# Four-head attention layers of a graph network: the own-row multiply moved from GpSimd to VectorE, with a new order of steps

## The chip, the cores and the metric

One Trainium2 chip, one of its cores. The time is the device time of one execution of the whole program in microseconds (us); the median of three runs is given. The engines work through their own instruction queues in order and wait for each other on semaphores: TensorE (PE, weight loads as PEld), VectorE (DVE), ScalarE (ACT), GpSimd (POOL) and SyncE (SP, which here only issues DMA transfers).

## What is computed

The input is a graph of 50,000 nodes with 128 features and 25,000 edges sorted by destination. Four graph layers follow each other, each with a residual and a layer norm; the last one holds three attention convolutions, and the first two of those are what this document is about:

```python
xp = (x @ W).reshape(n, H, C)                    # H = 4 heads, C = 32
e = leaky_relu(a_src[src] + a_dst[dst], 0.2)     # edges and one loop per node
m = segment_max(e, dst);  ex = exp(e - m[dst])
s = segment_sum(ex, dst); alpha = ex / s[dst]
out = segment_sum(xp[src] * alpha[:, :, None], dst)
h = relu(out.reshape(n, H * C) + b)
```

Every node also has a loop to itself, so a row of `out` is the sum of the gathered rows of its edges and of its own row, each times a weight per head.

## The kernel before, in words

Nodes without incoming edges are done in a dense pass. The edges are padded to 25,088 slots, 49 chunks of 512 (four tiles of 128), and these go through eight layers one after the other, with a barrier of all engines between layers: `first`, `gat2_0` to `gat2_2`, `mean`, `gat4_0`, `gat4_1` and `heads`. The change concerns `gat4_0` and `gat4_1`. All 24 ring buffers of 128 x 512 floats lie in one SBUF array; `gat4_0` uses 14 of them for gathered rows (G), 3 for own rows (H), and `gat4_1` 15 and 3.

Chunks are taken in groups of 7, since the softmax over a group's scores is done as one chain of small operations. The steps per chunk, by the names that the text uses:

- `ga` (GpSimd, line 1043): four indirect DMA gathers, one for each tile, of the rows of the source nodes from a table in HBM. It waits for `ct` of the chunk 14 (15) earlier, which frees the buffer.
- `sp` (VectorE, L1054): the spread scan of the state, SBUF to SBUF.
- `pr` (TensorE, L363) transposes the gathered rows, `ea` (ScalarE, L1684) moves them out of PSUM, `sc` (TensorE, L1345) makes the scores. In `gat4_0` also `ot`, `oe`, `os`: transpose, eviction (L1688) and store of the own state.
- `ld` (SyncE, L1613): the load of the chunk's own rows from the table into an H buffer. It waits until the store of the chunk three earlier has landed, which used the same buffer.
- `mg` (VectorE, L1717): gathered rows times edge weights, 128x512, in place, both inputs in SBUF. It waits for `pr` and for the end of the group's chain (`fo`).
- `mh` (GpSimd, L1636): loaded own rows times loop weights, in place, same shape. It waits for `fo` and for the load.
- `ct` (TensorE, L368): transposes both scaled buffers and adds them in PSUM; waits for `mg`, `mh` and the combine scan two chunks back.
- `cs` (VectorE, L1496): the combine scan, the segment sum along the chunk, read from PSUM.
- `rl` (ScalarE, L1693) adds the bias and takes the relu, `rw` (TensorE, L374 in `gat4_0`, L363 in `gat4_1`) forms the rows for the next layer, `re` (ScalarE, L1696) moves them into the same H buffer, `st` (SyncE, L1031) stores them. `ps` (VectorE, L1501) puts the state back.

The chain of a group is `ev m1 mrow m2 mcol m3 ex s1 srow s2 scol s3 fin fo`, on ScalarE (`ev`, `ex`, `fo`), VectorE (`m`, `s`) and TensorE (the rest).

The order of the work on each queue is written out beforehand: `ORDER` (from line 142) gives each layer a period, the offset of the chain's end and, for each step, an engine and an offset; `turns_of` (line 120) adds chunk number times period and sorts by the sum. The numbers have no other effect than this order: an engine takes the next step when its semaphores allow it. Before the change the order of `gat4_0` in the middle of a layer is on GpSimd `ga35 mh24 ga36 mh25`, on VectorE `cs21 sp33 mg22 ps20 cs22`, and on TensorE `ct21 sc31 pr32 ot33 rw21 ct22`; in `gat4_1` on VectorE `cs21 mg22 sp33 ps21 cs22` and on TensorE `ct21 sc31 pr32 rw21 ct22`. After group 6's last `sc` come 10 more `ct` with no gathers and no scores beside them.

Of the kernel before, what the change touches and what calls it, by code (L numbers as in the profile page):

```python
# [8 lines left out]
ALU = mybir.AluOpType  # L9
# [8 lines left out]
GC = 7  # L18
# [28 lines left out]
def chunk_at(layer, i):  # L47
    return ECH - 1 - i if layer in BACKWARD else i
# [71 lines left out]
def turns_of(period, chain_end, score_steps, chain_steps, combine_steps):  # L120
# [10 lines left out]
    for q, (lo, hi) in enumerate(GROUPS):  # L131
# [34 lines left out]
        "no:act:298 xt:pe:280 xe:act:348 pw:pe:310 re:act:385 st:sp:404",  # L166
        "",
        ""),
    "gat4_0": (64, 338,
        "ga:pool:-40 sp:dve:-36 pr:pe:52 ea:act:78 sc:pe:88 ot:pe:-11 oe:act:60 os:sp:73",  # L170
        "ev:act:140 m1:dve:135 mrow:pe:145 m2:dve:153 mcol:pe:168 m3:dve:176 ex:act:215 s1:dve:192 srow:pe:214 "
        "s2:dve:216 scol:pe:242 s3:dve:244 fin:pe:276 fo:act:296",
        "ld:sp:-87 mh:pool:-47 mg:dve:-43 ct:pe:-2 cs:dve:-8 rl:act:26 rw:pe:39 ps:dve:105 re:act:77 st:sp:59"),
    "gat4_1": (64, 330,
        "ga:pool:114 sp:dve:10 pr:pe:67 ea:act:94 sc:pe:108",
        "ev:act:153 m1:dve:152 mrow:pe:155 m2:dve:152 mcol:pe:163 m3:dve:176 ex:act:203 s1:dve:202 srow:pe:230 "
        "s2:dve:212 scol:pe:257 s3:dve:246 fin:pe:299 fo:act:309",
        "ld:sp:-166 mh:pool:130 mg:dve:-26 ct:pe:13 cs:dve:16 rl:act:44 rw:pe:70 ps:dve:68 re:act:105 st:sp:-29"),
    "heads": (120, 345,
        "ga:pool:-205 sp:dve:-33 pr:pe:32 ea:dve:80 sc:pe:119 rt:pe:148 ra:act:208",  # L180
        "ev:act:161 m1:dve:165 mrow:pe:196 m2:dve:193 mcol:pe:216 m3:dve:196 ex:act:209 s1:dve:226 srow:pe:262 "
# [8 lines left out]
def build(nc, a, out, dbg):  # L190
    ctx = ExitStack()
    with ctx:
# [63 lines left out]
        st = sb("st", [P, DL, TILES, 6])  # L256
# [17 lines left out]
        asc_ = [sb(f"asc{i}", [P, P]) for i in range(2)]  # L274
# [15 lines left out]
        S = {}  # L290
# [14 lines left out]
        def chain_wait(eng, layer, q, name):  # L305
            if q < 0:
                return
            turn = SOFT.index(layer) * NG + q
            for s, steps in ((CV, V_STEPS), (CT, T_STEPS), (CA, A_STEPS)):
                if name in steps:  # L310
                    eng.wait_ge(s, turn * len(steps) + steps.index(name) + 1)
# [46 lines left out]
        def settle(eng, s):  # L358
            eng.sem_inc(s, 1)  # L359
# [630 lines left out]
        def buf(layer, kind, n):  # L990
            at, size = BUFS[layer][kind]
            return ring[at + n % size]
# [46 lines left out]
        def gather_rows(pool, layer, i, into):  # L1039
            number, col = SOURCE[layer]  # L1040
            for j in range(TILES):
                t = chunk_at(layer, i) * TILES + j
                pool.indirect_dma_start(rows(into)[:, j, :], None, table[number],  # L1043
                                        bass.IndirectOffsetOnAxis(ap=grow[:, t, col:col + 1], axis=0))\
                    .then_inc(gathered.sem(layer, i), 16)
# [286 lines left out]
        def weight_heads(w, layer, i):  # L1332
            q, l = i // GC, chunk_at(layer, i) % GC
            four = w[q % 2][:, :].rearrange("p (h l t) -> p t h l", t=TILES, h=HEADS)[:, :, :, l]
            return four.unsqueeze(3).to_broadcast([P, TILES, HEADS, P // HEADS])

        def by_head(b):
            return b.rearrange("p (t h f) -> p t h f", t=TILES, h=HEADS)
# [284 lines left out]

        def gat4_pool(pool, layer):
            def step(name, i):
                if name == "ga":
                    pool.wait_ge(S["ct"].sem, S["ct"].done(layer, i - G_SIZE[layer]))
                    settle(pool, s_dsc)
                    gather_rows(pool, layer, i, buf(layer, "G", i))
                else:  # L1630
                    chain_wait(pool, layer, i // GC, "fo")
                    settle(pool, s_dsc)
                    pool.wait_ge(loaded_own.sem(layer, i), loaded_own.landed(layer, i))
                    settle(pool, s_dsc)
                    b = buf(layer, "H", i)
                    nc.gpsimd.tensor_tensor(by_head(b), by_head(b), weight_heads(asc_, layer, i), ALU.mult).then_inc(S["mh"].sem, 1)  # L1636
            take_turns("pool", layer, step)

        def gat4_tensor(pe, layer):
# [64 lines left out]
        def gat4_vector(dve, layer):  # L1704
            v = nc.vector
            score_columns(dve, GAT4.index(layer) + 1)

            def step(name, i):
                if name in V_NAMES:
                    chain_vector(dve, layer, name, i)  # L1710
                elif name == "sp":
                    spread(dve, layer, i)
                elif name == "mg":
                    chain_wait(dve, layer, i // GC, "fo")
                    dve.wait_ge(S["pr"].sem, S["pr"].done(layer, i))
                    b = buf(layer, "G", i)
                    v.tensor_tensor(by_head(b), by_head(b), weight_heads(alc, layer, i), ALU.mult).then_inc(S["mg"].sem, 1)  # L1717
                elif name == "cs":
                    dve.wait_ge(S["rl"].sem, S["rl"].done(layer, i - 2))
                    combine_scan(dve, layer, i)  # L1720
                else:
                    put_state(dve, layer, i)
            take_turns("dve", layer, step)
# [216 lines left out]
```

## Time and profile before

| | before |
|---|---|
| median of 3 runs | 4891.25 us (4890.15 to 4905.48) |
| the profiled execution | 4891.62 us, its span 4889.8 us |
| busy over the span | PE 84%, DVE 73%, ACT 58%, POOL 55% |
| `gat4_0` and `gat4_1` | from about 3529 to 4314 us |
| `mh`: POOL L1636, 98 instructions | 108.9 us busy, mean 1112 ns |
| `re`: ACT L1696, 98 evictions | 58.3 us busy, mean 595 ns |
| `mg`: DVE L1717, 98 instructions | 71.4 us busy, mean 729 ns |

How to read it: the shares of the whole span are means over ten stages with different limits, so they say little about these two layers. Their own windows and timelines do. A busy TensorE isn't TensorE at its peak, since the matmuls overlap; the granted clock (PEclk) is a share of 2.4 GHz. "Idle before" is the time in which an engine had nothing running just ahead of an instruction, and what follows the arrow is what released it, where the trace shows it; "issue" means that it shows nothing.

### The profile page before, as it was taken

To read this page: it belongs to the slowest core of one execution; us is meant where nothing else is said; L and a number is where in the kernel's file an instruction comes from. 1 tells how busy PE (TensorE), PEld (TensorE's weight loads), DVE (VectorE), ACT (ScalarE), POOL (GpSimd) and SP (SyncE) were. 2 spreads that over 40 slices of the span, in tenths; PEclk is the share of its full clock that TensorE was granted. 3 is DMA by queue.
4 is the path that set the end of the run, shared out by engine and by line. 5 is a ranking of instruction groups with operands and counts; after the bars stand their busy time and mean duration, and the time that the engine had idled before them with its cause. 6 is when DMAs were issued, how large, how long until landed. Compare 5 with 4: busy or idle time off the path is not lost. (4 is left out here: it accounts for less than half of the span.)

```text
span 4889.8 us, 93505 instructions
## 1 busy us (share of the span) xinstructions
PE 4104.1 (84%) x29228; PEld 3488.7 (71%) x29228; DVE 3565.6 (73%) x10831; ACT 2816.0 (58%) x6796; POOL 2708.0 (55%) x2558
## 2 busy tenths in 40 slices
PE   2699999999999889899789779858788778869997
PEld 1588888888888556577567656647677767769996
DVE  6688888888888444477568569957657647759997
ACT  0466666666666455467647659967633313237776
POOL 0577777777200000276377366537688568647774
PEclk7899999999999899999899899969999879879999
DMA  2455567777544233355424335533345424322221
GB/s 67 162 165 171 171 212 251 258 250 251 200 171 157 87 98 91 89 135 152 117 78 123 103 93 140 143 85 100 91 132 146 128 73 119 109 62 72 69 72 51
DMA packets 688409, 640.71 MB, mean 131 GB/s; under 512 B 78183, under 2 KB 533306, under 8 KB 686977
## 3 DMA queue, kind: packets, MB, share of 16 engines
q1 hardware_dynamic: 604816, 483.69, 31.2%
q0 software_dynamic: 83184, 152.34, 11.9%
q8 instruction: 163, 2.67, 0.2%
q14 instruction: 246, 2.01, 0.1%
HBM read 274.06 MB, written 364.47 MB: 131 GB/s over the span
## 5 line engine op out<-in xcount | busy, mean ns | idle before, releaser
L1043 POOL DMA_INDIRECT work<-table,grow x1372 | 1548.4, 1129 | 1571.9 <-SPq L353 1055.6
L363 PE MATMUL bank<-ident,work 128*128 128x128 f32 x7128 | 1010.5, 281 | 314.0 <-ACT work L1576 54.0
L363 PEld LDWEIGHTS bank<-ident,work 128*128 128x128 f32 x7128 | 825.3, 145 | 405.3 <-issue 111.3
L900 ACT ACTIVATE work<-bank 128x512 f32<-128x512 f32 x1000 | 571.0, 595 | 280.1 <-PE bank L363 162.8
L374 PEld LDWEIGHTS bank<-gS,work 128*128 128x128 f32 x3576 | 466.4, 201 | 136.6 <-ACT work L898 52.2
L374 PE MATMUL bank<-gS,work 128*128 128x128 f32 x3576 | 512.7, 289 | 55.0 <-ACT work L898 30.1
L368 PEld LDWEIGHTS bank<-ident,work 128*128 128x128 f32 x2548 | 326.9, 154 | 237.6 <-issue 214.3
L1496 DVE TENSOR_TENSOR_SCAN work<-same,work,bank 128x512 f32<-128x512 uint8 x258 | 328.9, 1275 | 207.0 <-PE bank L368 166.2
L368 PE MATMUL bank<-ident,work 128*128 128x128 f32 x2548 | 380.3, 296 | 100.9 <-issue 91.4
L793 POOL DMA_INDIRECT work<-in_x,work x392 | 385.4, 983 | 123.6 <-issue 109.7
L955 DVE TENSOR_SCALAR work<-work,mv,rs 128x128 f32<-128x128 f32 x1600 | 452.5, 357 | 1.8
L1054 DVE TENSOR_TENSOR_SCAN work<-same,work 128x512 f32<-128x512 uint8 x343 | 435.8, 1270 | 5.0 <-SPq L353 4.1
L374 PE MATMUL bank<-V,work 128*128 128x128 f32 x2384 | 347.2, 290 | 37.4 <-ACT work L1693 17.0
L940 DVE BATCH_NORM_STATS2 st<-work 128x6 f32<-128x128 f32 x1600 | 339.8, 273 | 16.3 <-issue 14.7
L374 PEld LDWEIGHTS bank<-V,work 128*128 128x128 f32 x2384 | 299.2, 197 | 72.3 <-ACT work L900 30.9
L1517 DVE SCALAR_TENSOR_TENSOR work<-work 128x512 f32<-128x512 f32 x294 | 198.6, 675 | 201.0 <-ACT work L1454 194.3
L930 DVE TENSOR_TENSOR work<-bank,work 128x512 f32<-128x512 f32 x300 | 203.9, 680 | 190.5 <-PE bank L384 122.5
L776 POOL DMA_INDIRECT node_row<-work x196 | 194.2, 991 | 210.5 <-DVEq L353 146.2
L1083 ACT ACTIVATE work<-work,neg_mean,rs 128x128 f32<-128x128 f32 x588 | 241.4, 482 | 63.2 <-DVE neg_mean L1073 63.1
L384 PEld LDWEIGHTS bank<-seg,work 128*128 128x128 f32 x1992 | 270.5, 197 | 9.5
L384 PE MATMUL bank<-seg,work 128*128 128x128 f32 x1992 | 271.6, 281 | 0.0
L1743 POOL DMA_INDIRECT out<-work,first_row x196 | 198.9, 1015 | 98.6 <-issue 53.6
(324 smaller groups left out, 8496.5 us busy)
## 6 DMA issues: line engine op xcount, KB each, us to landing
table<-work SPq DMA_DIRECT2D x1043, 256.0 KB, 2.6
work<-table SPq DMA_DIRECT2D x245, 256.0 KB
work<-own SPq DMA_DIRECT2D x147, 256.0 KB, 2.8
work<-in_x SPq DMA_DIRECT2D x105, 256.0 KB
out<-work SPq DMA_DIRECT2D x100, 256.0 KB
own<-work SPq DMA_DIRECT2D x98, 256.0 KB
work<-table,grow POOLq DMA_INDIRECT x1372, 2.9
work<-in_dst_all SPq DMA_DIRECT2D x8, 1568.5 KB, 7.1
```

The source lines that it names most:

```text
L363: ins = nc.tensor.transpose(dst[:, j * P:(j + 1) * P], src[:, j * P:(j + 1) * P], ident[:, :])
L368: ins = nc.tensor.matmul(dst[:, j * P:(j + 1) * P], src[:, j * P:(j + 1) * P], ident[:, :], start=first and j == 0, stop=last and j == TIL ...
L374: ins = nc.tensor.matmul(dst[:, j * P:(j + 1) * P], src[:, j * P:(j + 1) * P], mat[:, :], start=True, stop=True)
L384: ins = nc.tensor.matmul(dst[:, j * P:(j + 1) * P], src[:, j * P:(j + 1) * P], mat[:, :], start=False, stop=stop and j == TILES - 1)
L793: pool.indirect_dma_start(rows(xring[n])[:, j, :], None, a["x"], bass.IndirectOffsetOnAxis(ap=cols[:, t:t + 1], axis=0)).then_inc(s_xg[n], 16)
L900: ins = nc.scalar.activation(d[buf][l], bank[l][:, :], ACT.Copy)
L940: ins = v.bn_stats(st[:, l, j, :], y[:, j * P:(j + 1) * P])
L955: ins = v.tensor_scalar(d[normed[n]][l][:, j * P:(j + 1) * P], y[:, j * P:(j + 1) * P], mv[:, l, j, 0:1], rs[:, l, j:j + 1], ALU.subtract, ...
L1043: pool.indirect_dma_start(rows(into)[:, j, :], None, table[number], bass.IndirectOffsetOnAxis(ap=grow[:, t, col:col + 1], axis=0))\
L1054: nc.vector.tensor_tensor_scan(piece, same_as_before(layer, i), piece, start, ALU.mult, ALU.add).then_inc(S["sp"].sem, 1)
L1083: ins = nc.scalar.activation(to[:, j * P:(j + 1) * P], src[:, j * P:(j + 1) * P], ACT.Identity, bias=neg_mean[:, n, j:j + 1], scale=rs[:, ...
L1496: v.tensor_tensor_scan(along(layer, into), same_as_before(layer, i), along(layer, bank[4 + i % 2][:, :]), start, ALU.mult, ALU.add).then_i ...
```

## The change

`mh` is taken out of GpSimd's program and put into VectorE's, with the same two waits (end of the chain, load landed) and the same operation, so 98 multiplies of 128x512 change engine; GpSimd keeps only the gathers. The two layers' entries in `ORDER` are new: other periods and offsets.

```diff
-    "gat4_0": (64, 338,
-        "ga:pool:-40 sp:dve:-36 pr:pe:52 ea:act:78 sc:pe:88 ot:pe:-11 oe:act:60 os:sp:73",
-        "ev:act:140 m1:dve:135 mrow:pe:145 m2:dve:153 mcol:pe:168 m3:dve:176 ex:act:215 s1:dve:192 srow:pe:214 "
-        "s2:dve:216 scol:pe:242 s3:dve:244 fin:pe:276 fo:act:296",
-        "ld:sp:-87 mh:pool:-47 mg:dve:-43 ct:pe:-2 cs:dve:-8 rl:act:26 rw:pe:39 ps:dve:105 re:act:77 st:sp:59"),
-    "gat4_1": (64, 330,
-        "ga:pool:114 sp:dve:10 pr:pe:67 ea:act:94 sc:pe:108",
-        "ev:act:153 m1:dve:152 mrow:pe:155 m2:dve:152 mcol:pe:163 m3:dve:176 ex:act:203 s1:dve:202 srow:pe:230 "
-        "s2:dve:212 scol:pe:257 s3:dve:246 fin:pe:299 fo:act:309",
-        "ld:sp:-166 mh:pool:130 mg:dve:-26 ct:pe:13 cs:dve:16 rl:act:44 rw:pe:70 ps:dve:68 re:act:105 st:sp:-29"),
+    "gat4_0": (60, 338,
+        "ga:pool:37 sp:dve:-2 pr:pe:77 ea:act:113 sc:pe:134 ot:pe:36 oe:act:77 os:sp:37",
+        "ev:act:168 m1:dve:146 mrow:pe:151 m2:dve:150 mcol:pe:187 m3:dve:171 ex:act:206 s1:dve:180 srow:pe:208 "
+        "s2:dve:207 scol:pe:216 s3:dve:258 fin:pe:306 fo:act:330",
+        "ld:sp:-93 mh:dve:-47 mg:dve:-63 ct:pe:-18 cs:dve:-8 rl:act:68 rw:pe:50 ps:dve:105 re:act:97 st:sp:28"),
+    "gat4_1": (66, 330,
+        "ga:pool:404 sp:dve:-9 pr:pe:63 ea:act:82 sc:pe:113",
+        "ev:act:137 m1:dve:153 mrow:pe:169 m2:dve:163 mcol:pe:173 m3:dve:175 ex:act:196 s1:dve:198 srow:pe:229 "
+        "s2:dve:236 scol:pe:245 s3:dve:251 fin:pe:284 fo:act:308",
+        "ld:sp:-145 mh:dve:-33 mg:dve:-20 ct:pe:13 cs:dve:28 rl:act:61 rw:pe:67 ps:dve:84 re:act:97 st:sp:1"),
...
         def gat4_pool(pool, layer):
             def step(name, i):
-                if name == "ga":
-                    pool.wait_ge(S["ct"].sem, S["ct"].done(layer, i - G_SIZE[layer]))
-                    settle(pool, s_dsc)
-                    gather_rows(pool, layer, i, buf(layer, "G", i))
-                else:
-                    chain_wait(pool, layer, i // GC, "fo")
-                    settle(pool, s_dsc)
-                    pool.wait_ge(loaded_own.sem(layer, i), loaded_own.landed(layer, i))
-                    settle(pool, s_dsc)
-                    b = buf(layer, "H", i)
-                    nc.gpsimd.tensor_tensor(by_head(b), by_head(b), weight_heads(asc_, layer, i), ALU.mult).then_inc(S["mh"].sem, 1)
+                pool.wait_ge(S["ct"].sem, S["ct"].done(layer, i - G_SIZE[layer]))
+                settle(pool, s_dsc)
+                gather_rows(pool, layer, i, buf(layer, "G", i))
             take_turns("pool", layer, step)
...
+                elif name == "mh":
+                    chain_wait(dve, layer, i // GC, "fo")
+                    dve.wait_ge(loaded_own.sem(layer, i), loaded_own.landed(layer, i))
+                    b = buf(layer, "H", i)
+                    v.tensor_tensor(by_head(b), by_head(b), weight_heads(asc_, layer, i), ALU.mult).then_inc(S["mh"].sem, 1)
```

Sorted out by `turns_of`, the middle of a layer becomes: `gat4_0` on VectorE `cs21 mg22 mh22 sp33 ps20 cs22`, on TensorE `ct21 rw20 ot32 sc31 pr32 ct22`, on SyncE `ld21 st19 os31 ld22` (before `ld21 os30 st19 ld22`); `gat4_1` on VectorE `cs21 mh22 mg22 sp33 ps21 cs22`, on TensorE and SyncE as before. In the chunks with a chain, `gat4_0` has on VectorE `m1 cs m2 mg m3 mh sp s1 ps s2 cs`, and `gat4_1` `m1 cs m2 mh m3 mg sp s1 ps cs mh s2 mg s3`.

## Rows read from the trace of the kernel before

**Rows 1.** Windows, a group of each layer: us, PE, PEld, DVE, ACT, POOL busy, PEclk.

```profile
3690.60:3741.20 50.60, 41.64 (x359) 39.72 (x358) 36.91 (x55) 18.33 (x38) 42.97 (x36) 1.00 0.51 147
4098.00:4146.00 48.00, 39.29 (x303) 37.20 (x303) 37.10 (x54) 14.32 (x30) 40.13 (x35) 0.89 0.41 116
```

**Rows 2.** Timeline of POOL, one plain chunk of `gat4_0`: start, duration, instruction, idle before.

```profile
3709.43 0.94 POOL L1043 DMA_INDIRECT work<-table,grow  x1 [0.31 <-issue]
3710.68 1.82 POOL L1043 DMA_INDIRECT work<-table,grow  x1 [0.30 <-issue]
3712.80 0.95 POOL L1043 DMA_INDIRECT work<-table,grow  x1 [0.30 <-issue]
3713.77 1.08 POOL L1636 TENSOR_TENSOR work<-work,asc 128x512 f32<-128x512 f32 x1
3715.01 0.98 POOL L1043 DMA_INDIRECT work<-table,grow  x1 [0.16 <-issue]
```

**Rows 3.** Timeline of DVE in the same chunk: `cs`, `sp`.

```profile
3709.29 1.28 DVE L1496 TENSOR_TENSOR_SCAN work<-same,work,bank 128x512 f32<-128x512 uint8 x1 [3.22 <-PE bank L368]
3710.48 1.26 DVE L1054 TENSOR_TENSOR_SCAN work<-same,work 128x512 f32<-128x512 uint8 x1
```

**Rows 4.** Timeline of PE there: this chunk's `ct` and the start of the next.

```profile
3708.09 1.06 PE L368 MATMUL bank<-ident,work 128*128 128x128 f32 x8 [1.35 <-issue]
...
3714.95 0.41 PE L368 MATMUL bank<-ident,work 128*128 128x128 f32 x2 [1.35 <-issue]
```

**Rows 5.** Waits, 3640 to 3842.4, four groups of `gat4_0`: total us, times, longest.

```profile
PE bank L1211 <- DVE seg L1272: 3.1, 8, 1.8
...
PE bank L1220 <- DVE seg L1324: 0.8, 1, 0.8
```

**Rows 6.** Waits, 4050 to 4242, four groups of `gat4_1`.

```profile
PE bank L1220 <- DVE seg L1324: 4.6, 4, 1.2
...
PE bank L1216 <- DVE erow L1276: 3.2, 4, 0.8
```

**Rows 7.** Timeline of a plain chunk of `gat4_1`, DVE and POOL.

```profile
4106.20 0.67 DVE L1717 TENSOR_TENSOR work<-work,alc 128x512 f32<-128x512 f32 x1
...
4106.38 1.30 POOL L1043 DMA_INDIRECT work<-table,grow  x1 [0.30 <-issue]
4106.79 1.28 DVE L1054 TENSOR_TENSOR_SCAN work<-same,work 128x512 f32<-128x512 uint8 x1
...
4107.98 0.67 DVE L1501 SCALAR_TENSOR_TENSOR work<-same,work 128x512 f32<-128x512 uint8 x1
4107.99 1.47 POOL L1043 DMA_INDIRECT work<-table,grow  x1 [0.30 <-DMA work<-table]
```

**Rows 8.** Groups by line and shape, 3480 to 4400: the chain's first two DVE operations.

```profile
L1288 DVE SCALAR_TENSOR_TENSOR seg<-seg 128x128 f32<-128x128 f32 x15 | 19.9, 1327 | 0.5
...
L1287 DVE SCALAR_TENSOR_TENSOR seg<-seg 128x128 f32<-128x128 f32 x15 | 4.4, 290 | 1.0 <-ACT seg L1239 0.9
```

**Rows 9.** Timeline: the 1st and 39th `cs` of `gat4_0`, then of `gat4_1`.

```profile
3598.36 1.22 DVE L1496 TENSOR_TENSOR_SCAN work<-same,bank 128x512 f32<-128x512 uint8 x1 [4.82 <-PE bank L368]
...
3863.80 1.28 DVE L1496 TENSOR_TENSOR_SCAN work<-same,work,bank 128x512 f32<-128x512 uint8 x1 [2.42 <-PE bank L368]
...
3997.51 1.22 DVE L1496 TENSOR_TENSOR_SCAN work<-same,bank 128x512 f32<-128x512 uint8 x1 [2.87 <-PE bank L368]
...
4254.52 1.28 DVE L1496 TENSOR_TENSOR_SCAN work<-same,work,bank 128x512 f32<-128x512 uint8 x1 [3.16 <-PE bank L368]
```

**Rows 10.** Timeline of the tail of `gat4_0`: two `ct`, a store, a load, a multiply.

```profile
3902.37 1.91 PE L368 MATMUL bank<-ident,work 128*128 128x128 f32 x8
...
3903.30 0.38 SPq L1031 DMA_DIRECT2D table<-work  x1
...
3905.67 0.37 SPq L1613 DMA_DIRECT2D work<-table  x1
...
3908.37 0.85 PE L368 MATMUL bank<-ident,work 128*128 128x128 f32 x3
3908.70 1.07 POOL L1636 TENSOR_TENSOR work<-work,asc 128x512 f32<-128x512 f32 x1 [5.14 <-DMA work<-table]
```

## The prediction

> **What bounds the kernel now.** First the windows of the two four-head layers: one group of 7 chunks is 50.6 us in gat4_0 and 48.0 us in gat4_1 (the windows repeat, four in a row), and GpSimd is the busiest engine in both, TensorE next, VectorE 37 us [rows 1]. Then GpSimd's timeline over one chunk: four gathers, the own-row multiply (mh), four gathers again, with nothing between them but 0.30 us after a gather and 0.16 us after the multiply [rows 2]. So the 28 x 0.30 us that count as idle are part of the gathers, and GpSimd has no slack: it paces both layers at 6.86 us in a plain chunk. TensorE shows the other side: 1.35 us idle ahead of each chunk's combine transposes (ct), put down to "issue" because no releaser is seen; the multiply that the one at 3714.95 needs ended at 3714.85 [rows 2, 4]. The steps of the last 11 combine chunks (after 3863.80 and 4254.52) run without gathers and have another limit [rows 9, 10].
>
> **What a gather costs beside VectorE.** A free gather is 0.94 us. The one that starts 0.20 us after VectorE's spread scan takes 1.82, ending 0.76 after that scan's end [rows 2, 3]. Beside the gathered-row multiply (mg) one takes 1.30 and ends 0.81 after mg; beside the state update (ps) one takes 1.47 and ends 0.81 after it [rows 7]. The combine scan, which reads PSUM, delays none: the gather begun 0.14 us into it takes 0.94 [rows 2, 3]. A scan begun while a gather already runs doesn't delay it either (4106.79) [rows 7]. So a gather waits only when it begins inside a VectorE instruction that takes both inputs from SBUF, until that one instruction ends; since 0.76 to 0.81 of its 0.94 us are left then, the point at which it can be held lies about 0.15 us in.
>
> **The change, part by part.**
> (1) mh leaves GpSimd. From the end of the fourth gather (3713.75) to the start of the next chunk's first is 1.26 us; between plain gathers it is 0.30; and the gather after the multiply is 0.98 instead of 0.94 [rows 2]. That is 1.00 us per chunk, 7.0 us per group: GpSimd's group is then 43.6 in gat4_0 and 41.0 in gat4_1, with delays as now.
> (2) The same multiply comes to VectorE. Its twin mg has the same shape and costs 0.67, 0.59 from start to next start [rows 7]; 4.1 us per group. GpSimd's multiply also holds VectorE up now: the chain's first two operations have one shape and average 290 and 1327 ns [rows 8], about 1 us per group that goes away. So VectorE comes to 37 + 4.1 - 1 = 40 us per group, under the 41 and 43.6 of (1): close, but it doesn't bound by itself.
> (3) What mh costs the gathers. Lower bound 0: it stands in the row mg, mh, spread scan, ps (gat4_1: mh, mg, scan, ps), one unbroken stretch of 3 us, and a gather released at the end of one instruction needs 0.76 to 0.81 + 0.30 + 0.15 = 1.25 us before the next can be held. Two, at most three, of a chunk's four gathers can be caught, and going through the positions the delays add up to 0.57 to 1.2 us, middle 0.9; now they are 0.87 (gat4_0) and 0.36 + 0.53 = 0.89 (gat4_1) [rows 2, 7]. Upper bound: each mh catches one gather for its full 0.59, 4.1 us per group. Below nothing I exclude, since nothing is taken off VectorE. I take 0.6 us per group, near the lower end, because the stretch is unbroken, and keep both ends.
> The Trainium skill (SBUF — State Buffer, Who interferes with whom) says that a tensor_tensor with both inputs in SBUF takes only the shared read interface, and that a probe saw it not stalling DMA issued from GpSimd. The gathers of [rows 7] are held beside two-input instructions all the same, by 0.36 and 0.53 us; by the page they wouldn't be, and mh would cost them nothing.
> (4) TensorE becomes the near rival for the bound. Its busy time per group is 41.6 and 39.3 [rows 1]; the waits on VectorE's chain steps that the new order doesn't remove are (3.1 + 0.8)/4 = 1.0 and (4.6 + 3.2)/4 = 2.0 us per group [rows 5, 6]. So TensorE alone allows 42.6 and 41.3. Its plain chunk in gat4_0 is 6.86 - 1.35 = 5.5 [rows 4]. With GpSimd at 44.2 and 41.6 and TensorE 0.3 to 1.6 below, they don't mesh perfectly: 0.8 us on top. Forecast per group: **45.0** in gat4_0 and **42.4** in gat4_1, 6.43 and 6.06 us per chunk.
> (5) The stretch. From the first combine scan to the 39th are 38 steps: 3863.80 - 3598.36 = 265.4 us and 4254.52 - 3997.51 = 257.0 [rows 9]. After: 38 x 6.43 = 244.3, less 2.7 because the first chunks run faster than the group's mean already now and GpSimd no longer waits with chunks 12 and 13's gathers for mh0: 241.6, gain 23.8. gat4_1: 38 x 6.06 = 230.2, gain 26.8. The lead of the gathers (14 and 15 buffers ahead of ct) is untouched; the phase starts and the score chunks ahead of the first combine have GpSimd gathering without a gap and nothing removed: 0.
> (6) The new order of gat4_0 puts the product with the next weights (rw) one chunk later, behind the next ct; gat4_1 keeps it. It counts in the tail, where now ct, scan, relu, rw and the next ct form a loop: 3902.37 to 3908.37 is 6.00 us [rows 10]. Afterwards the next ct waits for mg and mh instead: ct 1.91 [rows 10], scan 1.19 [rows 3], mg 0.59 and mh 0.67 as in [rows 7], hand-overs 0.3, together 4.7. The other loop is the three own-row buffers: store to load 2.37, load to multiply 3.03 [rows 10], mh 0.7 and hand-overs 0.3, and before the store one chunk (the next ct comes first) and that ct, rw and the eviction, about 2.9 with ct at 1.06 [rows 4]: 3P = P + 9.3, P = 4.65; with ct and rw at 1.91, as here, 5.5. I take 5.5 against 6.0 over 7 chunks: gain 3.5 in gat4_0, 0 in gat4_1, where the loop stays (bounds -3 to +6).
> The load issues on SP and their number stay; only the os and st issues swap. VectorE now waits for the load in mh, and the spread scan, ps and next combine scan queue behind it. In gat4_0 the load lands about 0.3 us ahead of mh's turn (the store two chunks back at +2.9, 5.4 for both transfers, mh at P + 3.0 with P = 5.5); TensorE asks for the result another 1.9 us later. Cost 0 while that cover holds, else the lateness per chunk.
> Sum: 23.8 + 26.8 + 3.5 = 54 us. The profiled run took 4891.6 (span 4889.8), within 0.4 of the median 4891.25, so 4891.6 - 54 = **4837.6 us**.
>
> **Rivals.**
> A, mh gives the time back through the gathers: full 0.59 per chunk in both layers. GpSimd gains 0.41 x 38 x 2 = 31, less phase losses, plus the tail: 4858 to 4870. For it: mg and ps do it now. Against: the unbroken stretch. Chance 0.16; at its end, with delays of 0.87 as in the longest gather, 0.13 x 76 = 10 us remain, no measurable change.
> B, VectorE's order becomes the bound: three mh stand between chain steps (before m3, s1, s2), 1.8 us per group, and TensorE waits for m2, s2, s3. Then gat4_0 46.8, gat4_1 44.5: gains 14 + 16 + 3 = 33, 4858. Against: chain waits are 1 to 2 us per group now. Chance 0.12.
> C, mh costs the gathers nothing and TensorE meshes: 42.8 and 41.3, gains 34 + 34 + 6: 4818. For it: the unbroken stretch of (3). Against: [rows 7]. Chance 0.15. The rule quoted from the Trainium skill under (3) would lead here too, by another way.
> D, slower: the own-row buffer loop. ct, rw one chunk later, store, load, mh, ct over three buffers: P = (9.3 + x)/2 with x what the transfers take beyond 5.4 us. It bounds from x = 0.3 to 1.7 on at the forecast's pace, and the kernel is slower than before only when P passes 6.86, x over 4.4 us. At x = 5, P = 7.15: 38 x 0.17 = 6 us lost against the mean step of 6.98 in gat4_0, and gat4_1 the same way with VectorE held behind the load: together about 15, 4907. Against: the two transfers are 2.37 and 3.03 [rows 10], and DMA traffic grows only with the rate. Chance 0.05.
> E, no change beyond 0.3%: A at its end, or the end of each layer is held by the chain of the last group whatever the gathers do. Against: GpSimd has no gap until its last gather. Chance 0.04.
>
> **How the numbers follow.** Forecast (4824 to 4852) 0.48, A 0.16 (0.03 of it at its end, no change), B 0.12, C 0.15, D 0.05, E 0.04. The likeliest gives 4837.6. The range takes in C with some margin and A and B: **4804 to 4870**. No change is within 0.3% (15 us), which is about what a measurement here can tell apart. Faster 0.48 + 0.13 + 0.12 + 0.15 = 0.88, same 0.07, slower 0.05.
>
> **What would show it.** GpSimd's row with 98 multiplies gone, 98 of about 0.67 us on VectorE; GpSimd still without gaps between gathers but 45 and 42 us groups; mean gather time in these layers not above 1.3 us (A: 1.35 to 1.4); TensorE's idle ahead of ct under 0.5 us and a new wait of the score transposes for gathers (if instead TensorE has no gap at all, C); the tail step in gat4_0 near 5.0. It is wrong if VectorE's mh shows long waits for the load, or if gathers stand still for ct, since then GpSimd isn't the bound.

## The result, and the profile after

The changed kernel takes 4813.97 us, the median of four runs (4808.74 to 4817.51), where the kernel before takes 4896.35 in four (4890.15 to 4905.48): a ratio of 0.9829, 95% interval 0.9808 to 0.9851. The profiled executions took 4817.51 and 4891.62 us, their spans are 4815.7 and 4889.8. The forecast was 54 us less by such executions; it is 74.

From the page of the kernel after, its busy times:

```profile
PE 4081.1 (85%) x29228; PEld 3477.2 (72%) x29228; DVE 3578.2 (74%) x10929; ACT 2815.6 (58%) x6796; POOL 2603.4 (54%) x2460
```

The groups by line of the two layers (3531 to 4238 us) show the gathers, where the multiply is now, and what it waits for:

```profile
L1043 POOL DMA_INDIRECT work<-table,grow x392 | 455.6, 1162 | 207.5 <-issue 113.4 <-SPq L353 88.6 <-PE bank L368 5.5
...
L368 PE MATMUL bank<-ident,work 128*128 128x128 f32 x784 | 113.6, 293 | 19.2 <-issue 10.6 <-DVE work L1709 8.6
...
L1714 DVE TENSOR_TENSOR work<-work,asc 128x512 f32<-128x512 f32 x98 | 66.4, 678 | 11.0 <-DMA work<-table 8.6 <-ACT sp_col L1254 2.2
L1709 DVE TENSOR_TENSOR work<-work,alc 128x512 f32<-128x512 f32 x98 | 66.1, 674 | 3.6 <-ACT sp_col L1254 3.4
...
L1288 DVE SCALAR_TENSOR_TENSOR seg<-seg 128x128 f32<-128x128 f32 x14 | 4.2, 299 | 0.5
```

98 `mh` of 0.678 us on VectorE (L1714), with 8.6 us of waits for the load in all. The chain's operation that took 1327 ns beside GpSimd's multiply [rows 8] takes 299. TensorE's idle ahead of `ct` (L368) is 19.2 us; the same view of before, over its own two layers (3531 to 4317), has

```profile
L1043 POOL DMA_INDIRECT work<-table,grow x393 | 451.9, 1150 | 152.2 <-issue 100.1 <-SPq L353 44.1 <-DMA work<-table 4.0
...
L368 PE MATMUL bank<-ident,work 128*128 128x128 f32 x784 | 118.9, 301 | 71.3 <-issue 71.1
```

One of these 393 gathers (1.84 us) belongs to the next layer. The 392 of the two layers take 455.6 us now and 450.1 before: GpSimd lost its multiplies, and the gathers became about 5.5 us dearer in all.

The windows of one group of each layer, after (us, then PE, PEld, DVE, ACT, POOL busy, PEclk, as in [rows 1]):

```profile
3637.34:3681.01 43.67, 40.75 (x359) 39.55 (x358) 37.92 (x61) 18.18 (x37) 34.91 (x29) 1.00 0.63 176
4044.74:4085.92 41.18, 36.69 (x302) 35.65 (x302) 37.74 (x62) 14.33 (x30) 32.95 (x28) 0.92 0.48 133
```

A better measure, used for all kernels below as **the group**, is a third of the time from the 8th to the 29th combine scan. (After, in gat4_0, these start at 3637.34 and 3766.51.) It fell from 50.87 to 43.06 us in gat4_0 and from 47.82 to 41.02 in gat4_1. The gathers in that stretch average 1.257 and 1.159 us before, 1.233 and 1.195 after, 0.30 apart where nothing stands between them. GpSimd's sum for gat4_0 closes: before 28 x (1.257 + 0.30) + 7 x 1.00 = 50.6, after 28 x (1.233 + 0.30) = 42.9. For gat4_1 it closes before, 28 x (1.159 + 0.30) + 7.0 = 47.9, and not after: 28 x (1.195 + 0.30) = 41.9, and the group is 41.02. GpSimd works there without a gap and still falls behind: 82 gathers start while the combine scans use up 84, and its lead over them shrinks from 13.25 chunks at the 15th scan to 12.5 at the 36th. So the group says what GpSimd needs only where the lead stays as it is.

Over a whole layer the account closes in both (timeline of POOL, from the start of the first gather to the end of the last). gat4_0 had 327.0 us and has 291.1, gat4_1 316.5 and 283.4. After, this is 196 gathers, 231.4 and 223.7 us, and 195 gaps of about 0.305 us; GpSimd never stands still for a buffer. Before, the gathers took 229.9 and 219.8 us, and the 37 and 38 multiplies among them added 37.5 and 37.1. GpSimd is done 35.9 and 33.1 us earlier; the 39th combine scan, 4.0 and 5.0 us behind the last gather (before 7.3 and 8.4), comes 39.2 and 36.6 us earlier after the layer's start.

But GpSimd is hardly alone any more. TensorE's waits in three groups of gat4_0 after, then in three of gat4_1 (us in total, times, longest):

```profile
PE bank L1216 <- DVE erow L1276: 4.0, 6, 1.0
...
PE bank L363 <- DMA work<-table,grow: 1.9, 2, 1.1
...
PE bank L1220 <- DVE seg L1324: 0.8, 3, 0.3
...
PE bank L1211 <- DVE seg L1272: 0.2, 1, 0.2
```

```profile
PE bank L1211 <- DVE seg L1272: 5.8, 3, 2.0
PE bank L1216 <- DVE erow L1276: 4.1, 3, 1.4
PE bank L1220 <- DVE seg L1324: 3.4, 3, 1.1
PE bank L368 <- DVE work L1709: 0.2, 1, 0.2
```

TensorE's busy time plus these waits makes up the group in both layers: 40.75 + 6.9/3 = 43.1, and 36.69 + 13.5/3 = 41.2. That it adds up says little; what counts is that only 0.6 us of a group are waits for gathers in gat4_0, and none in gat4_1. Without them TensorE would take 42.4 and 41.0 us, beside the 42.9 and 41.9 of GpSimd: the two limits lie within 1 us of each other.

Now the layers by their parts. The timeline of VectorE after: each layer's first operation, its first and its 39th combine scan ([rows 9] has those scans of before):

```profile
3530.67 0.17 DVE L1694 COPY srcp<-src 128x4 f32<-128x4 f32 x1 [7.21 <-SPq L353]
...
3593.76 1.22 DVE L1496 TENSOR_TENSOR_SCAN work<-same,bank 128x512 f32<-128x512 uint8 x1 [1.86 <-PE bank L368]
...
3826.57 1.28 DVE L1496 TENSOR_TENSOR_SCAN work<-same,work,bank 128x512 f32<-128x512 uint8 x1 [2.82 <-PE bank L368]
...
3892.08 0.17 DVE L1694 COPY srcp<-src 128x4 f32<-128x4 f32 x1 [4.46 <-SPq L353]
...
3960.50 1.22 DVE L1496 TENSOR_TENSOR_SCAN work<-same,bank 128x512 f32<-128x512 uint8 x1 [2.99 <-PE bank L368]
...
4181.27 1.28 DVE L1496 TENSOR_TENSOR_SCAN work<-same,work,bank 128x512 f32<-128x512 uint8 x1 [2.16 <-PE bank L368]
```

| us | gat4_0 before, after | forecast | measured | gat4_1 before, after | forecast | measured |
|---|---|---|---|---|---|---|
| start to 1st `cs` | 69.7, 63.1 | 0 | -6.6 | 68.8, 68.4 | 0 | -0.4 |
| 1st to 39th `cs` | 265.4, 232.8 | -23.8 | -32.6 | 257.0, 220.8 | -26.8 | -36.2 |
| 39th to 49th | 57.7, 57.5 | -3.5 | -0.2 | 54.1, 50.8 | 0 | -3.3 |
| to the next layer | 7.2, 8.0 | 0 | +0.8 | 6.3, 6.3 | 0 | 0 |

Together -78.5, and +4.4 in the rest of the program, which the change doesn't touch: -74.1.

### The profile page after: what moved, and what is told of

Read it like the earlier page. It is cut to its first block and busy times, and to the rows that moved or that the text cites. A ratio compares the mean times of both kernels' runs of the same rounds, so it can differ in the third digit from the quotient of the medians.

```text
span 4815.7 us, 93407 instructions
## 1 busy us (share of the span) xinstructions
PE 4081.1 (85%) x29228; PEld 3477.2 (72%) x29228; DVE 3578.2 (74%) x10929; ACT 2815.6 (58%) x6796; POOL 2603.4 (54%) x2460
## 5 line engine op out<-in xcount | busy, mean ns | idle before, releaser
L368 PEld LDWEIGHTS bank<-ident,work 128*128 128x128 f32 x2548 | 324.8, 152 | 176.9 <-issue 143.7
L368 PE MATMUL bank<-ident,work 128*128 128x128 f32 x2548 | 374.4, 293 | 49.4 <-issue 31.1
```

The costliest lines, as they stand in the source:

```text
L368: ins = nc.tensor.matmul(dst[:, j * P:(j + 1) * P], src[:, j * P:(j + 1) * P], ident[:, :], start=first and j == 0, stop=last and j == TIL ...
```

## The experiments

Each kernel was timed beside the kernel before on the same chip, and the ratios are to that; "group" is as defined above, gat4_0 then gat4_1.

| kernel | ratio (95%) | group | mean gather there |
|---|---|---|---|
| before | 1 | 50.87, 47.82 | 1.257, 1.159 |
| after | 0.9829 (0.9808 to 0.9851) | 43.06, 41.02 | 1.233, 1.195 |
| e1_old_order | 0.9855 (0.9815 to 0.9896) | 42.99, 41.83 | 1.229, 1.188 |
| e2_new_order_pool | 0.9994 (0.9975 to 1.0013) | 48.51, 48.76 | 1.125, 1.151 |
| e3_mh_tiny | 0.981 (0.9761 to 0.9859) | 41.76, 40.91 | 1.087, 1.148 |
| e4_mh_twice | 0.9907 (0.9881 to 0.9934) | 44.24, 44.51 | 1.196, 1.138 |
| e5_no_self_scores | 0.9847 (0.9816 to 0.9877) | 42.78, 43.03 | 1.204, 1.195 |
| e6_pool_extra | 0.9837 (0.9805 to 0.9868) | 43.09, 41.15 | 1.245, 1.182 |
| e7_rw_later | 0.987 (0.9846 to 0.9895) | 43.26, 41.22 | 1.250, 1.184 |
| e8_ps_scalar | 0.984 (0.9804 to 0.9876) | 42.32, 40.56 | 1.196, 1.093 |
| e9_pool_memsets | 1.0021 (1.0007 to 1.0036) | 47.68, 47.06 | 1.128, 1.127 |
| e10_tiny_no_self | 0.98 (0.9779 to 0.9821) | 39.51, 40.07 | 1.088, 1.125 |
| e11_after_again | 0.9861 (0.9845 to 0.9877) | 43.01, 40.92 | 1.249, 1.191 |
| e12_old_order_again | 0.9868 (0.9844 to 0.9892) | 42.97, 41.49 | 1.229, 1.212 |

**The parts of the change.** e1_old_order moves the multiply and keeps the old order of all else:

```diff
-        "ld:sp:-87 mh:pool:-47 mg:dve:-43 ct:pe:-2 ...
+        "ld:sp:-87 mh:dve:-42 mg:dve:-43 ct:pe:-2 ...
-        "ld:sp:-166 mh:pool:130 mg:dve:-26 ct:pe:13 ...
+        "ld:sp:-166 mh:dve:-27 mg:dve:-26 ct:pe:13 ...
```

> The multiply mh on VectorE as in the changed kernel, but in the order of before: mh stands right beside mg, nothing else moved. Theory 1 (GpSimd paces, and what the move takes off it is the whole gain): groups of 43 to 44 us in gat4_0 and 41 us in gat4_1, 4815 to 4830 us against 4896 of before. Theory 2 (the new order carries a good part, because with the old one TensorE waits for VectorE's chain steps or for rw): groups of 46 us and more, 4840 to 4860 us.

e2_new_order_pool has the new order and leaves the multiply on GpSimd:

```diff
-        "ld:sp:-93 mh:dve:-47 mg:dve:-63 ct:pe:-18 ...
+        "ld:sp:-93 mh:pool:10 mg:dve:-63 ct:pe:-18 ...
-        "ld:sp:-145 mh:dve:-33 mg:dve:-20 ct:pe:13 ...
+        "ld:sp:-145 mh:pool:420 mg:dve:-20 ct:pe:13 ...
```

> The other half alone: mh stays on GpSimd between the gathers (four gathers, mh, four gathers), all else in the new order. Theory 1: groups back at 50.6 and 48.0 us, only the start of gat4_0 and its tail may keep some us: 4880 to 4896 us. Theory 2: 4850 to 4870 us.

The move alone gives 0.9855, with 0.9829 in its interval: the move is the whole gain. e2's 0.9994 says less than it seems to, since the multiply's place on GpSimd in e2 has a cost of its own. Once per group of gat4_0 GpSimd stands still ahead of it, for the end of the chain (timeline of POOL in e2):

```profile
3687.34 1.38 POOL L1636 TENSOR_TENSOR work<-work,asc 128x512 f32<-128x512 f32 x1 [1.48 <-ACT sp_col L1254]
```

There 3.01 us lie between two gathers instead of 1.26, and the sum is 28 x (1.125 + 0.30) + 7.0 + 1.75 = 48.6, where 48.51 was measured. Against before, e2's gat4_0 is 7.4 us shorter and its gat4_1 3.5 us longer. The new order with the multiply a little later on GpSimd wasn't tried. Whether the order adds anything to the move was asked again by the changed kernel (e11_after_again, no edit) and e1's kernel (e12_old_order_again) side by side:

> The changed kernel as it is, beside e12 on the same chip, to tell what the new order is worth beyond the move: ratio to the kernel before 0.981 to 0.985. In the traces the two layers took 707.6 us here and 713.7 us with the old order.

> e1 again beside e11. If the new order gives the 6 us that the two traces differ by: 0.1 to 0.15% slower than e11. If the order matters little: within 0.1%, which the intervals can't tell from the former; over 0.3% apart would be a real part for the order.

0.9861 and 0.9868, with intervals that overlap nearly whole. In the traces the new order with the move starts gat4_0's combine earlier (63.1 and 63.7 us after the layer's start, against 68.3 and 69.7 in e1 and e12) and gat4_1's group is 0.5 to 0.9 us shorter; the whole time doesn't show it. The two orders can't be told apart.

**What `mh` costs on VectorE.** e3_mh_tiny shrinks it to one column (the own rows stay unscaled but for that column), e4_mh_twice puts a second operation of the same shape ahead of it, which leaves the data as they are:

```diff
-v.tensor_tensor(by_head(b), by_head(b), weight_heads(asc_, layer, i), ALU.mult)
+v.tensor_tensor(b[:, 0:1], b[:, 0:1], weight_heads(asc_, layer, i)[:, 0, 0, 0:1], ALU.mult)
```

> Changed kernel with mh cut to one column on VectorE (0.67 us becomes about 0.1; the own rows aren't scaled but for that column). If mh still costs the gathers 0.6 us per group, as the prediction took: 5.3 groups x 2 layers x 0.6 = 6 us less and something from the tail, 4800 to 4808 us. If the gathers' delays don't depend on it and GpSimd paces: within 5 us of the changed kernel's 4814. If VectorE or TensorE behind it paces: 0.6 x 7 = 4 us per group, 45 us in all, 4770 us.

```diff
+link(dve, v.tensor_tensor(b, b, b, ALU.max))
 v.tensor_tensor(by_head(b), by_head(b), weight_heads(asc_, layer, i), ALU.mult)
```

> Changed kernel with a second 128x512 VectorE instruction of about 0.67 us ahead of each mh, both inputs in SBUF (maximum of the rows with themselves), linked to mh by a semaphore. VectorE comes to about 37.8 + 5 = 43 us per group, as much as the group is now. If GpSimd paces with an unbroken stretch costing nothing: little change in gat4_0, 4814 to 4835 us. If VectorE is as near as its busy time says: groups of 46 us and more, 4850 to 4880 us. Mean gather time tells what the extra instruction costs the gathers: 1.20 us now in gat4_0.

Without `mh` the mean gather of gat4_0 falls by 0.146 us, 28 x 0.146 = 4.1 us per group, and in gat4_1 by 1.3. Between e2 and after, which have the same order and differ in `mh`'s engine, it rises by 28 x 0.108 = 3.0 and 1.2, though GpSimd's own standstill in e2 may have a part in that. Yet the group of e3 is only 1.3 us shorter than after's in gat4_0, and here is why (its window of one group, then TensorE's only wait in three groups):

```profile
3633.14:3674.90 41.76, 40.32 (x359) 39.53 (x358) 34.32 (x61) 18.16 (x37) 32.61 (x31) 1.00 0.64 180
```

```profile
PE bank L1216 <- DVE erow L1276: 4.0, 6, 1.0
```

40.32 + 4.0/3 = 41.65: TensorE, with its wait for the chain's step on VectorE and none for gathers, makes up the 41.76. GpSimd, whose 28 gathers need 28 x (1.087 + 0.30) = 38.8, runs ahead: 90 gathers in the three groups instead of 84. So `mh` costs the gathers 3 to 4 us per group in gat4_0, near the upper bound of (3), and only 1.3 of it reach the group. e3's ratio, 0.981, isn't clear of after's: what these traces tell is in the groups, not in the whole time.

e4's second operation doesn't lengthen the gathers at all (1.196 and 1.138, shorter than after's), and the group is 44.24 and 44.51. Its windows show the third engine:

```profile
3645.34:3689.52 44.18, 40.70 (x358) 39.52 (x357) 42.55 (x68) 18.17 (x37) 35.34 (x30) 1.00 0.61 169
4063.60:4108.03 44.43, 37.91 (x303) 35.49 (x302) 42.25 (x69) 14.33 (x30) 34.22 (x31) 0.92 0.46 129
```

VectorE, 42.6 of 44.2, is now the busiest, and TensorE has no wait for gathers left in that stretch. The second operation's 4.6 and 4.5 us of work on VectorE lengthen the groups by 1.2 and 3.5, so by estimate it has some 3.4 and 1.0 us to spare in the changed kernel. e8_ps_scalar takes load off VectorE, by copying the state on ScalarE (the mask of that operation is left out):

```diff
-  ... rl:act:68 rw:pe:50 ps:dve:105 re:act:97 ...
+  ... rl:act:68 rw:pe:50 ps:act:105 re:act:97 ...
+                elif name == "ps":
+                    act.wait_ge(S["rl"].sem, S["rl"].done(layer, i))
+                    ins = nc.scalar.activation(part(layer, i), buf(layer, "R", i), ACT.Copy)
```

> Changed kernel with the state update ps as a copy on ScalarE instead of VectorE (the mask is left out): one instruction with both inputs in SBUF less per chunk, 4.1 us per group off VectorE. If gathers are held mainly by such instructions and GpSimd paces: their mean time falls from 1.23 and 1.16 to 1.13 to 1.18 us in the middle, groups 1 to 3 us shorter, 4785 to 4805 us. If the delays come from the spread scan alone: 4810 to 4814 us.

4 us less on VectorE (37.9 to 33.95 in the window) and gathers 0.037 and 0.102 us shorter: the groups lose 0.7 and 0.5 us, and the ratio, 0.984, doesn't leave the interval of after.

**Which engine sets the changed kernel.** e5_no_self_scores leaves the score product of the loops out, which takes 3.6 and 3.2 us per group off TensorE's busy time (40.7 to 37.1, 36.5 to 33.3 over three groups); e6_pool_extra and e9_pool_memsets load GpSimd with work that nothing reads.

```diff
-                    score(pe, layer, i, ((slfp, part(layer, i)),), bank[1])
```

> Changed kernel without the four loop-score products of each chunk in gat4_0 and gat4_1 (the loops' scores are left out): TensorE has about 0.9 us less per chunk, 6 us per group of 40.7 and 36.3. If GpSimd paces both layers: within 5 us of the changed kernel, 4809 to 4819 us, with TensorE's idle grown by as much. If TensorE paces gat4_0: its group falls from 43.1 to 41 or less, 4800 us or under.

```diff
+                n = GAT4.index(layer) * ECH + i
+                nc.gpsimd.memset(st[:, n // 24, n % 24 // 6, n % 6:n % 6 + 1], 0.0)
```

> Changed kernel with one memset of a single column on GpSimd after each chunk's four gathers, 98 in all, on nobody's path otherwise. If GpSimd paces both layers through their gathers, each memset with its hand-over (0.1 to 0.4 us) shows for every chunk gathered: 10 to 35 us slower, 4825 to 4850 us. If GpSimd only keeps up with another engine: no change, 4809 to 4819 us.

```diff
+                for n in range(3 * (GAT4.index(layer) * ECH + i), 3 * (GAT4.index(layer) * ECH + i) + 3):
+                    if n:
+                        pool.wait_ge(s_spare, n)
+                    nc.gpsimd.memset(spare[:, :], 0.0).then_inc(s_spare, 1)
```

> Changed kernel with three memsets of 128x200 on GpSimd after each chunk's four gathers, each waiting for the one before: the single column of e6 took 0.12 us and fitted into the 0.30 us between two gathers, so it tested nothing; these are estimated at 0.7 to 1.2 us per chunk beyond that gap. If the gathers bound the changed kernel (by 43 us per group against TensorE's 41.7 in gat4_0): 0.7 to 1 us for every chunk while gathers run, groups of 48 us and more, 4865 to 4895 us. If TensorE bounds and GpSimd only fills its time: up to 1 us per chunk is hidden in part, groups of 44 to 45 us, 4825 to 4845 us.

In e5 TensorE is busy 36.6 instead of 40.75 us of a group in gat4_0, and the group is 42.78 against 43.06. The freed time became waits for gathers, and at the same time for the chain. The window, and TensorE's waits in three groups:

```profile
3628.92:3671.18 42.26, 36.59 (x302) 34.97 (x301) 37.82 (x62) 18.20 (x37) 33.73 (x29) 0.96 0.65 175
```

```profile
PE bank L363 <- DMA work<-table,grow: 6.8, 4, 2.1
PE bank L1216 <- DVE erow L1276: 4.1, 6, 1.0
PE bank L1220 <- DVE seg L1324: 3.5, 3, 1.2
PE bank L1211 <- DVE seg L1272: 2.3, 4, 1.2
```

In gat4_1 e5's group is even 2 us longer than after's (43.03), with 11.0 us of waits for gathers in three groups. It has less lead to use up: its first combine scan comes at 63.8 us with 11.75 chunks gathered, after's at 68.4 with 13.0. Up to the 39th scan the layer takes 291.1 us against 289.2, with GpSimd's last gather done at 285.8 and 284.2.

e6 tested nothing. Its memset takes 0.12 us and fits into the gap that stands between any two gathers:

```profile
3699.89 0.95 POOL L1043 DMA_INDIRECT work<-table,grow  x1 [0.30 <-issue]
3700.84 0.12 POOL L1630 MEMSET st<- 128x1 f32 x1
3701.14 1.84 POOL L1043 DMA_INDIRECT work<-table,grow  x1 [0.19 <-issue]
```

The time from one gather's end to the next one's start stays 0.30 us, memset and all. e9 was made because of this, with three wide memsets per chunk, at GpSimd's timeline:

```profile
3695.49 0.94 POOL L1045 DMA_INDIRECT work<-table,grow  x1 [0.30 <-issue]
3696.43 0.93 POOL L1634 MEMSET spare<- 128x200 f32 x3
3697.86 0.95 POOL L1045 DMA_INDIRECT work<-table,grow  x1 [0.49 <-issue]
3699.11 2.69 POOL L1045 DMA_INDIRECT work<-table,grow  x1 [0.30 <-issue]
```

From the end of one gather to the start of the next are 1.43 us instead of 0.30, 1.13 us per chunk, where `mh` took 1.00 in the kernel before: and e9 is at 1.0021, the whole gain given back. Its gathers are 0.105 and 0.068 us shorter, so 7 x 1.13 - 28 x 0.105 = +5.0 us per group in gat4_0 by GpSimd's sum, and +4.6 is measured; in gat4_1 both are +6.0. TensorE waits 15.0 us for gathers in three groups of gat4_0. GpSimd's time still counts to the full.

e10_tiny_no_self joins e3 and e5 (own rows unscaled but for a column, loop scores left out), so that neither the gathers' delay by `mh` nor TensorE holds the kernel up.

```diff
-                    score(pe, layer, i, ((slfp, part(layer, i)),), bank[1])
-v.tensor_tensor(by_head(b), by_head(b), weight_heads(asc_, layer, i), ALU.mult)
+v.tensor_tensor(b[:, 0:1], b[:, 0:1], weight_heads(asc_, layer, i)[:, 0, 0, 0:1], ALU.mult)
```

> e3 and e5 together: mh cut to one column and the loop scores left out, so VectorE, the gathers' delays and TensorE are all relieved. e3 alone gave a group of 41.76 us in gat4_0 with TensorE at 40.3 plus 1.4 of waits for the chain, e5 alone 42.8 with TensorE waiting for gathers. If the two bounds lie side by side, as I now think, both together give clearly more than either: gat4_0 at 38 to 39.5 us per group (28 gathers of 1.07 to 1.10 us with 0.30 each), gat4_1 39 to 40.5, time 4770 to 4785 us. If a third thing (the chain of small steps on VectorE) holds the group: 41 us still, 4795 to 4805 us.

In gat4_0 its group is 39.51, below both 41.76 (e3) and 42.78 (e5): each of the two bounds held up the kernel that had only the other one taken away. GpSimd's sum is 28 x 1.388 = 38.9. In gat4_1 (40.07 against 40.91 and 43.03) the sum is 28 x 1.425 = 39.9. The ratio, 0.98, isn't clear of e3's.

**A try for more.** gat4_1 keeps the old place of `rw` ahead of the next `ct`. e7_rw_later puts it behind, as gat4_0 now has it:

```diff
-  ... rl:act:61 rw:pe:67 ps:dve:84 ...
+  ... rl:act:61 rw:pe:80 ps:dve:84 ...
```

> Changed kernel with gat4_1 treated as gat4_0 is: rw one chunk later, behind the next ct. In the tail of gat4_1 the loop ct, scan, relu, rw, ct (5.05 us per chunk) is opened. If that loop sets the tail: steps of 4.2 to 4.7 over 7 to 10 chunks, 3 to 6 us less, 4808 to 4811 us; the middle unchanged since GpSimd paces. Against: the three own-row buffers bind at 4.65, and nothing changes.

0.987, no gain. The last ten steps of gat4_1 take 54.3 us instead of 50.8 (53.4 in e11, the changed kernel again, so this isn't a clear loss). `ct` now waits for `mg` in nearly each of these chunks (TensorE's timeline of e7):

```profile
4202.02 1.97 PE L368 MATMUL bank<-ident,work 128*128 128x128 f32 x8 [4.10 <-DVE work L1709]
4206.65 1.10 PE L368 MATMUL bank<-ident,work 128*128 128x128 f32 x8 [1.80 <-DVE work L1709]
4211.98 1.79 PE L368 MATMUL bank<-ident,work 128*128 128x128 f32 x8 [3.81 <-DVE work L1709]
```

Of the kernels here that compute all of the layers, none beats the changed one.

## Why the prediction was right, and where its sizes were off

**What bounded the kernel: right.** GpSimd set the pace. Move its multiply and the gain is there (e1), give GpSimd as much other work and the gain is gone (e9); leave it there under the new order, and nothing is gained (e2, with the reserve said there).

**(1), 1.00 us per chunk: right.** Over a layer the 37 and 38 multiplies had added 37.5 and 37.1 us to GpSimd's work, their waits included. The groups of 43.6 and 41.0 us that it gave came out at 43.06 and 41.02, but the second one partly by luck: GpSimd needed 41.9 in that stretch, and its lead paid for the rest. Of the two terms put on top, the one for the gathers was there in gat4_1 and the one for meshing in neither layer.

**(2), VectorE: right that it doesn't bind, with one term too small.** It is busy 37.9 us per group where 40 was the estimate. The chain's operation fell to 299 ns as worked out, but GpSimd's multiply had held more than that one: in three groups of gat4_0 L1288 falls from 1.85 to 0.32 us, L1304 from 1.17 to 0.13 and L1323 from 0.82 to 0.29, in gat4_1 L1298 from 1.66 to 0.30. This is about 3 us per group that went away, where the prediction put 1. VectorE comes to bind only with one more operation of `mh`'s size (e4).

**(3), the gathers' cost: right on balance, by another way than it was put.** 0.6 us per group was taken from bounds of 0 and 4.1. From before to after the gathers changed by 28 x (1.233 - 1.257) = -0.7 and 28 x (1.195 - 1.159) = +1.0 us per group in the middle, and over the whole layers by +1.5 and +3.9 us, 0.2 and 0.6 per 28 gathers. But with the order kept (e2 to after) `mh` costs 3.0 and 1.2, and taking it away (e3) gives 4.1 and 1.3. As I read it, the delay of before was itself one of a rhythm: the multiply of 1.08 us on GpSimd fixed which of a chunk's gathers met which VectorE instruction, and moving it changed that for all of them. No run shows this step by step. What they do show is that the price of one more instruction couldn't be added to the delays of before; "below nothing I exclude" was wrong for the middle of gat4_0, which went there. The unbroken stretch as the reason for a low cost falls with e3's 4.1 us in gat4_0. So 0.6 was near the net of the two layers, by luck.

The rule of the Trainium skill (SBUF — State Buffer, Who interferes with whom), by which such a multiply wouldn't stall DMA issued from GpSimd, isn't borne out by e3: cutting the multiply down takes 0.146 us off the mean gather of gat4_0.

**(4), TensorE as the near rival: right in kind; the 0.8 for not meshing was the mis-sized term.** For gat4_0 42.6 was forecast, and the trace has 42.4 without the waits for gathers (41.76 in e3, which also takes load off VectorE). For gat4_1 41.3 was forecast and 41.0 came, but by luck: TensorE was busy 36.5 us instead of 39.3, at a granted clock of 0.93 instead of 0.89, and the waits for the chain's steps were 4.5 us instead of 2.0. Nothing had to be put on top: the group is GpSimd's sum of 42.9 and 0.1 in gat4_0, and 0.9 below its sum in gat4_1. The likely reason is the buffers, 14 and 15 chunks deep, which let the engines drift against each other; a kernel with fewer wasn't tried. That is what carried rival C, whose 4818 us is the nearest number to the result, but C's first half (`mh` costs the gathers nothing) is not how it came about.

**(5), the stretch: the sizes of (3) and (4).** 1.4 us too much per group on 38/7 = 5.4 groups, 7.6 us, is most of the 8.8 and 9.4 us by which the two stretches beat the forecast. The rest is that the whole stretch ran a little faster than its middle groups (232.8/38 x 7 = 42.9 and 220.8/38 x 7 = 40.7 us). The start of gat4_0, costed at 0, gave 6.6: e1 and e12 keep 68.3 and 69.7 us there, e2 and e11 have 65.8 and 63.7, so it is in the main the order's doing. But it is hardly a gain by itself, since GpSimd sets when the layer's gathers are done: e1 and e12 start 5 to 7 us later than after and reach the 39th scan only 2.9 and 4.5 us later (298.8 and 300.4 us after the layer's start against 295.9). The prediction had costed only GpSimd ahead of the first scan, and which engine's work gives the 6.6 us wasn't tried.

**(6), the tail: the loop right, what stands ahead of it missed.** Windows of gat4_0's last ten steps, the first four and the last six, before and then after:

```profile
3863.80:3887.34 23.54, 16.19 (x107) 14.51 (x106) 19.90 (x39) 6.73 (x17) 5.54 (x5) 0.83 0.31 89
3887.34:3921.50 34.16, 20.81 (x96) 18.41 (x96) 14.79 (x19) 7.91 (x12) 5.50 (x6) 0.60 0.30 87
```

```profile
3826.57:3853.50 26.93, 18.46 (x109) 17.22 (x109) 20.44 (x42) 6.66 (x17) 0.00 (x0) 0.67 0.27 78
3853.50:3884.10 30.60, 18.88 (x98) 17.59 (x98) 18.68 (x25) 7.27 (x12) 0.00 (x0) 0.67 0.33 95
```

The six steps of the loop gained 3.6 us (5.1 us per step, 5.5 forecast, 5.7 before). It is the order's doing: with the old one e1 and e12 have 34.1 and 34.2 us for them, with the new one e11 has 29.0, e7 31.5 and e6 32.7. The four ahead of them, in which the last group's chain runs, lost 3.4. One `ct` waits 2.15 us there, since `mh` now stands on VectorE behind four operations of the chain, and this step takes 9.4 us instead of 6.8 (9.4 in e11 too, 6.3 in e1 and e12). The granted clock is 0.67 instead of 0.83, but it counts for less: e7 has 0.84 there and still 25.7 us. In gat4_1 the loop stayed, and 3.3 us came from TensorE's clock: two of its last `ct` ran at the full one (the timeline of TensorE after).

```profile
4203.39 1.91 PE L368 MATMUL bank<-ident,work 128*128 128x128 f32 x8
...
4213.05 1.04 PE L368 MATMUL bank<-ident,work 128*128 128x128 f32 x8
4216.80 1.04 PE L368 MATMUL bank<-ident,work 128*128 128x128 f32 x8
```

Steps of 3.8, 3.8 and 4.0 us stand there beside ones of 5.0. The same kernel has 53.4 us for these ten steps in e11, and e8 has 50.7: it comes and goes, and isn't the change's.

**The rivals.** A is refuted for the net (mean gather not above 1.25 us, where A wanted 1.35 to 1.4), B by VectorE's 37.9 of 43.06 and groups of 43.06 and 41.02 where B wanted 46.8 and 44.5 (its waits for chain steps did grow in gat4_1, to 4.5 us per group), D by waits for the load of 8.6 us in 98 chunks and a tail that didn't grow, E by the result.

**What stays open.** Why the phase of gathers and VectorE settles so that the order of before had 1.257 us gathers and the same order without GpSimd's multiply has 1.229 (e1), although `mh` was added beside them; it was measured, not explained. And whether the order is worth anything: the same kernel came out at 0.9829 and 0.9861, which is more than the orders differ by.

## What to carry to other kernels

GpSimd, which issued indirect gathers back to back here, paid for an arithmetic operation in full, with its hand-over (1.00 us for a 128x512 multiply that VectorE does in 0.68), so give it away first; then look at what the next engine takes without its waits for the first (42.4 of 43.06 here), since that says how little the next step can bring. Where buffers let one engine run ahead, add up its work over the whole layer and not over a group in the middle. Don't add the price of one more instruction to delays that engines cause each other now: bound them from both sides, and test with the instruction taken away as well as doubled. Before you believe that an added load costs nothing, see in the timeline that it isn't hidden in a gap that was there anyway.

## What the runs showed of the hardware that wasn't expected

The prediction said that a gather can be held by the one VectorE instruction in which it begins. That is too simple. On the timelines of POOL and DVE after:

```profile
3755.72 3.45 POOL L1043 DMA_INDIRECT work<-table,grow  x1 [0.30 <-issue]
```

```profile
3754.79 1.24 DVE L1496 TENSOR_TENSOR_SCAN work<-same,work,bank 128x512 f32<-128x512 uint8 x1
3755.96 0.65 DVE L1709 TENSOR_TENSOR work<-work,alc 128x512 f32<-128x512 f32 x1
3756.54 0.67 DVE L1714 TENSOR_TENSOR work<-work,asc 128x512 f32<-128x512 f32 x1
3757.14 1.27 DVE L1054 TENSOR_TENSOR_SCAN work<-same,work 128x512 f32<-128x512 uint8 x1
```

This gather takes 3.45 us instead of 0.94. It ends at 3759.17, 0.76 after the end of the spread scan (3758.41), as the others do behind a single instruction (0.76 to 0.81 [rows 2, 3, 7]): it was held through `mg`, `mh` and the scan together. And it began in none of the three, but 0.24 us ahead of `mg`, inside the combine scan, which reads PSUM. The three longest gathers of these groups all began 0.23 or 0.24 us ahead of such a row. The kernel before has six of 3.07 or 3.08 us in three groups; each began 0.41 or 0.42 us ahead of the spread scan and was held through it and `mg`. The gather of [rows 7] began 0.18 us after the start of `mg` and was held by `mg` alone, though the scan followed without a gap. So whether a gather is held by one instruction or by the whole row seems to hang on when it begins. The line between the two is open: e11 has a gather of 3.06 us that began 0.15 us after the start of `mg` and was held through the row. e6 has one of 3.46 and e9 one of 2.69.

On GpSimd a memset of 128x1 takes 0.12 us and costs nothing between two gathers, while one of 128x200 takes 0.27 and after three of them 0.49 us pass before the next gather instead of 0.30.
